# Four side jobs of a later pair of blocks computed in the low-rank mixture stage instead of the grouped attention stage

**Profiler page.** The page is one execution under the profiler, slowest core; times in us unless marked ns, Lnnn a source line. Parts: engine busy times, 40 slices in busy tenths (PEclk is TensorE's granted clock), DMA queues, the critical chain, the costliest instruction groups (busy, mean ns, idle before and its releaser), DMA issues.

```text
span 1613.6 us, 16568 instructions
## 1 busy us (share of the span) xinstructions
PE 1459.9 (90%) x5279; PEld 787.1 (49%) x5290; DVE 1202.7 (75%) x1962; ACT 888.2 (55%) x1602; POOL 372.1 (23%) x239
## 2 busy tenths in 40 slices
PE   5889999999899999988999999768887888999998
PEld 2444565586344444444555555333233333477776
DVE  7796785574566377598898988686999999656655
ACT  6455475465233033369787878577865533344443
POOL 1002332250111011000000000030589866023332
PEclk9999999999899999999999999988999999999999
DMA  4001981540400000212120213002000000111110
GB/s 137 1 1 68 345 307 58 123 62 1 157 0 0 17 0 1 80 56 56 43 65 22 79 21 103 22 1 85 0 1 1 0 1 0 56 44 50 51 45 27
DMA packets 45942, 88.18 MB, mean 55 GB/s; under 512 B 10208, under 2 KB 27552, under 8 KB 43552
## 3 DMA queue, kind: packets, MB, share of 16 engines
q1 hardware_dynamic: 40768, 61.42, 13.1%
q0 software_dynamic: 5088, 25.69, 4.5%
HBM read 70.44 MB, written 7.22 MB: 48 GB/s over the span
## 4 chain that ended last, share of the span: by engine, by line
PE 34%; DVE 9%; ACT 6%; issue 4%; POOL 4%; PEldq 0%; DMA 0%; POOLq 0%; DVEq 0%; SPq 0%; ACTq 0%; PEld 0%
PE bank L159 25%; PE bank L3288 3%; POOL s_bu L3183 3%; DVE s_bu L3003 2%; PE bank L2528 2%; PE bank L2504 1%; DVE s_bu L2998 1%; PE bank L3214 1%; DVE g_p L2175 1%; PE bank L2515 1%; DVE g_th L2194 1%; POOL q_t L2751 1%; ACT g_p L2341 0%; PE bank L2503 0%; PEldq L147 0%
## 5 line engine op out<-in xcount | busy, mean ns | idle before, releaser
L3183 POOL TENSOR_TENSOR s_bu<-s_rep,s_du 128x1024 f32<-128x1024 f32 x64 | 150.5, 2356 | 88.7 <-ACT s_rep L3051 52.7
L2998 DVE TENSOR_TENSOR_SCAN s_bu<-bank,s_bu 128x1024 f32<-128x1024 f32 x64 | 146.1, 2282 | 4.7 <-POOL s_bu L3183 2.9
L159 PE MATMUL bank<-e_xs,e_wsp 128*128 128x512 f32 x528 | 127.8, 391 | 0.7 <-issue 0.7
L3288 PE MATMUL bank<-s_bu,ident 128*128 128x512 f32 x256 | 123.0, 603 | 0.7 <-DVE s_dl L2955 0.2
L2751 POOL TENSOR_TENSOR q_t<-q_t,q_g 128x704 f32<-128x704 f32 x8 | 13.8, 1719 | 426.1 <-ACT q_t L2796 426.1
L3067 ACT ACTIVATE bank<-s_dl,s_an 128x510 f32<-128x510 f32 x128 | 82.8, 683 | 53.1 <-DVE s_bu L2998 53.1
L159 PEld LDWEIGHTS bank<-e_xs,e_wsp 128*128 128x128 f32 x528 | 99.1, 188 | 22.8 <-issue 1.9
L159 PE MATMUL bank<-r_am,r_b 128*128 128x512 f32 x240 | 106.0, 592 | 1.4 <-DVE r_am L1795 1.4
L1861 ACT ACTIVATE r_sl<-bank 128x512 f32<-128x512 f32 x28 | 16.7, 597 | 128.7 <-PE bank L159 128.7
L159 PE MATMUL bank<-conditioned,g_wqk 128*128 128x512 f32 x160 | 79.9, 625 | 8.0 <-ACT g_th L2366 7.8
L3398 DVE TENSOR_TENSOR e_s<-e_s,bank 128x512 f32<-128x512 f32 (+1 forms) x50 | 34.3, 686 | 68.8 <-ACT e_s L3530 68.8
(11 more groups left out here) (533 smaller groups left out, 3551.2 us busy)
## 6 DMA issues: line engine op xcount, KB each, us to landing
g_turn<-g_q SPq DMA_DIRECT2D x64, 128.0 KB, 2.3
e_wgu<-in_e_gu SPq DMA_DIRECT2D x22, 256.0 KB, 2.7
b_vw<-b_values SPq DMA_DIRECT2D x48, 64.0 KB, 3.4
e_wd<-in_e_down SPq DMA_DIRECT2D x22, 128.0 KB, 2.6
r_w<-in_r_w SPq DMA_DIRECT2D x3, 896.0 KB, 9.3
g_wqk<-in_g_qk SPq DMA_DIRECT2D x4, 640.0 KB, 4.2
g_wgv<-in_g_gv SPq DMA_DIRECT2D x4, 640.0 KB, 3.9
g_wo<-in_g_wo SPq DMA_DIRECT2D x4, 512.0 KB, 3.4
```

What stands on the lines that cost most here:

```text
L159: last = e.matmul(out, lhs, rhs, start=start and n == 0, stop=stop and n == len(pairs) - 1, skip_group_check=True)
L2998: e.tensor_tensor_scan(b, flat(k.pairs[n % 2][:, :, :]), b, 0.0, ALU.mult, ALU.add).then_inc(k["s_scanned"].up(), 1)
L3183: e.tensor_tensor(m.bu[n % m.NBU][:, :, :], m.rep[:, 2 * np:2 * np + 2, :], m.du[:, et, half(h)].unsqueeze(1).to_broadcast([P, 2, HALF]), ...
L3288: summed = e.matmul(banks[6][:, :], k.ident[:, :], m.bu[(n - 1) % m.NBU][:, i, :], start=np == 0 and i == 0, stop=np == m.NP - 1 and i == ...
```

**Old kernel.**

| | before |
|---|---|
| time, median of 3 | 1616.33 us |
| the profiled execution's own time | 1614.88 us |
| span of the profile | 1613.6 us |
| TensorE busy | 1459.9 us, 90% |
| VectorE busy | 1202.7 us, 75% |
| ScalarE busy | 888.2 us, 55% |
| GpSimd busy | 372.1 us, 23% |
| mean granted TensorE clock | 0.972 of full |

**Reference program.**

```python
def factor(k, v, w, u, tf):                     # k = v = the side input, (B, T, C)
    ek = exp(min(k, 30)); ekv = ek * v
    decay = exp(-exp(w)) * (0.5 + 0.5 * tf)
    nf, df = scan(a -> a * decay + ekv), scan(b -> b * decay + ek)          # forward over T
    nb, db = the same two sums in reverse                                    # backward over T
    euk = exp(min(u + k, 30))
    num, den = nf + nb - ekv + euk * v, df + db - ek + euk
    return num / max(den, 1e-8) * (0.8 + 0.2 * tf)

x_in = sigmoid(x) * factor_l                    # for each of the eight blocks l = 0..7
# block 3: mixture of 8 experts, 2 chosen per token, one base matrix pair and a low-rank part per expert
# block 4: attention with 16 query heads in 4 groups and an output gate
```

**Change tried.** The side jobs of blocks 6 and 7 are taken out of the grouped attention. Each half of the mixture now holds four jobs: those of blocks 4 and 5 in the first half, those of blocks 6 and 7 in the second. Eight side operations stand ahead of each half's first mask multiplication, two behind each unit of the first expert and eleven behind each unit of the second. The two late factors find no room in SBUF during the mixture, so each of their four tiles is multiplied in place, stored to a DRAM tensor, and loaded back at the start of the grouped attention (block 6) and behind its first swaps (block 7). ScalarE's side steps follow the same numbers. In the mixture, the multiplication that closes a job now stands behind the third batch row of the next job's scans, where it stood behind the second.

```diff
...
 SBUF = 229344
 EPS = {2.0 ** -23: 0, 1e-6: 1, 1e-5: 2, 1.0: 3, -ROUND: 4, 2.0 ** -23 * 1e-6: 5, ROUND: 6}
 SLOT = (0, 1, 0, 1, 0, 1, 2, 0)
+LATE = 6, 7
 def half(h):
...
         self.backward_at = self.base
         self.nb = [b(f"wkv_nb{i}", [P, TOK]) for i in range(2)]
         self.db = [b(f"wkv_db{i}", [P, TOK]) for i in range(2)]
+        self.late = nc.dram_tensor("late_factors", [2, CT, P, TOK], F32).ap()
         self.high = self.base
         self.ahead = SBUF - 4 * (CT + TT) * 8
...
         nb, db = k.nb[j % 2], k.db[j % 2]
         if j:
             e.wait_ge(*k["wkv_num"].at(j))
+        if l == LATE[1]:
+            e.wait_ge(*k[f"late_stored{j % 2}"].at(16))
         e.tensor_scalar(k.euk[:, :], k.kv[:, ct, :], k.vcol("cond_u", l * CT + ct), 30.0, ALU.add, ALU.min).then_inc(k["wkv_exponent"].up(), 1)
         yield
         for b in range(NB):
...
     j = 2 * l + ct - 2
     e.wait_ge(*k["wkv_inverse"].at(j + 1))
     e.wait_ge(*k["wkv_num"].at(j + 1))
-    e.tensor_tensor(k.factors[SLOT[l]][:, ct, :], k.nb[j % 2][:, :], k.db[j % 2][:, :], ALU.mult).then_inc(k["factor_ready"].up(), 1)
+    if l in LATE:
+        e.tensor_tensor(k.nb[j % 2][:, :], k.nb[j % 2][:, :], k.db[j % 2][:, :], ALU.mult).then_inc(k["late_factor"].up(), 1)
+    else:
+        e.tensor_tensor(k.factors[SLOT[l]][:, ct, :], k.nb[j % 2][:, :], k.db[j % 2][:, :], ALU.mult).then_inc(k["factor_ready"].up(), 1)
 def wkv_exp(k, e, j):
...
 def condition_vector(k, e, l, h):
-    e.wait_ge(*k["factor_ready"].at(2 * l))
+    if l in LATE:
+        e.wait_ge(*k[f"load_factor{l}"].at(16))
+    else:
+        e.wait_ge(*k["factor_ready"].at(2 * l))
     e.wait_ge(*k["sigmoid"].at(2 * l + h + 1))
     e.tensor_tensor(k.XC[:, :, half(h)], k.XC[:, :, half(h)], k.factors[SLOT[l]][:, :, half(h)], ALU.mult).then_inc(k["conditioned"].up(), 1)
...
     FT = F // P
     DOWN = (4, 5), (2, 3)
+    SIDE = 8, 2, 11
     SELX, LOW, SEL = [((0, 1), (6, 7)), ((2, 3), (6, 7))], [((4, 5), (2, 3)), ((6, 7), (4, 5))], [(6, 7), (2, 3)]
     def __init__(self, k):
...
         e.dma_start(a[:, :, :], d[name]).then_inc(k["load_r_up"].up(16), 16)
     for a, name in ((m.a2, "r_a2"), (m.b2, "r_b2"), (m.w2, "r_w2")):
         e.dma_start(a[:, :, :], d[name]).then_inc(k["load_r_down"].up(16), 16)
+
+
+def lora_late_sync(k, e):
+
+    for l in LATE:
+        for ct in range(CT):
+            j = 2 * l + ct - 2
+            e.wait_ge(*k["late_factor"].at(j - 2 * LATE[0] + 3))
+            e.dma_start(k.late[l - LATE[0], ct], k.nb[j % 2][:, :]).then_inc(k[f"late_stored{j % 2}"].up(16), 16)
+
+
+def late_factor_sync(k, e, l):
+    e.dma_start(k.factors[SLOT[l]][:, :, :], k.late[l - LATE[0]].rearrange("c p t -> p c t")).then_inc(k[f"load_factor{l}"].up(16), 16)
 def lora_vector(k, e):
...
         e.tensor_copy(m.rows3[0:18, half(h)], banks[6 + h][0:18, :]).then_inc(k["r_rows_high"].up(), 1)
     units = m.order()
     for h in range(NH):
-        background = wkv_vector(k, e, [(4 + h, 0), (4 + h, 1)])
+        background = wkv_vector(k, e, [(4 + 2 * h, 0), (4 + 2 * h, 1), (5 + 2 * h, 0), (5 + 2 * h, 1)], 2)
+        step(background, m.SIDE[0])
         for c in range(CT):
             e.wait_ge(*k["r_spread_out"].at(6 * h + 2 * c + 2))
             if h:
...
             if x == 0:
                 e.wait_ge(*k["r_spread_out"].at(6 * h + 6))
             e.tensor_tensor(m.y[i][ft % 3][:, :], m.sl[i][:, :], m.rwb[:, i, :], ALU.mult).then_inc(k["r_weighted"].up(), 1)
-            step(background, 4)
+            step(background, m.SIDE[1 + i])
             if h and x == 8:
                 grouped_centre(k, e, 0)
         e.wait_ge(*k["r_second"].at(14 * h + 14))
...
         e.wait_ge(*k["r_rows_high"].at(h + 1))
         e.copy(m.rows[:, half(h)], banks[6 + h][0:18, :]).then_inc(k["r_rows_kept"].up(), 1)
     for h in range(NH):
-        background = wkv_scalar(k, e, [(4 + h, 0), (4 + h, 1)])
+        background = wkv_scalar(k, e, [(4 + 2 * h, 0), (4 + 2 * h, 1), (5 + 2 * h, 0), (5 + 2 * h, 1)])
         if h:
             e.wait_ge(*k["r_low_sum"].at(2))
         for c in range(CT):
...
             if before:
                 e.wait_ge(*k["r_weighted"].at(14 * h + before[-1] + 1))
             e.activation(m.sl[i][:, :], banks[2 * (ft % 2)][:, :], ACT.Silu).then_inc(k["r_gate"].up(), 1)
-            if x:
-                step(background, 4)
+            step(background, m.SIDE[1 + units[x - 1][1]] if x else m.SIDE[0])
         run_out(background)
...
         e.dma_start(a[:, :], d[name]).then_inc(k["load_g"].up(16), 16)
     for i in range(2):
         quantised_chunk(k, e, i)
+    for i in range(2):
+        e.wait_ge(*k[f"late_stored{i}"].at(32))
+    late_factor_sync(k, e, 6)
+    e.wait_ge(*k["conditioned"].at(10))
     for g in range(m.KV):
+        if g == 1:
+            late_factor_sync(k, e, 7)
         if g:
             grouped_swap_sync(k, e, 2 * g - 2)
             grouped_swap_sync(k, e, 2 * g - 1)
...
 def grouped_vector(k, e):
     m = k.grouped
-    background = wkv_vector(k, e, [(6, 0), (6, 1), (7, 0), (7, 1)])
     e.wait_ge(*k["load_g"].at(48))
     for i in range(2):
         grouped_shift(k, e, i)
...
                 grouped_inverse(k, e, now, 6)
             if s == 5 and n in (0, 1, 3, 5, 6):
                 quantised_greatest(k, e, (0, 1, 3, 5, 6).index(n))
-            if new is not None and s < 6:
-                step(background, 2)
-    grouped_last_vector(k, e, background)
-
-
-def grouped_last_vector(k, e, background):
+    grouped_last_vector(k, e)
+
+
+def grouped_last_vector(k, e):
     a = k.grouped.STEPS - 1
     l = a - 1
...
     grouped_gate(k, e, a, 1, 0)
     grouped_gate(k, e, a, 1, 1)
     quantised_weights(k, e, 2)
-    run_out(background)
     arrive(k, e)
     grouped_add(k, e, a, 0)
     condition_vector(k, e, 5, 0)
...
 def grouped_scalar(k, e):
     m = k.grouped
-    background = wkv_scalar(k, e, [(6, 0), (6, 1), (7, 0), (7, 1)], True)
     for n in range(m.PASSES - 2):
         new, now, old = grouped_pieces(m, n)
         for s in range(m.UNITS):
...
                     if now is not None:
                         grouped_turned_out(k, e, now, 0, 1)
                 grouped_log(k, e, new)
-                if n % 2:
-                    step(background, 1)
                 grouped_root(k, e, new, 0, 2)
                 if old is None:
                     grouped_tanh(k, e, new, 2)
                 grouped_root(k, e, new, 2, m.R + 1)
-                if n % 2:
-                    step(background, 1)
             if s == 6 and now is not None:
                 grouped_normal(k, e, now, 5)
             if s == 7 and now is not None:
...
                 grouped_normal(k, e, now, 6)
             if new is not None and s < 5:
                 grouped_copy(k, e, new, s)
-            if new is not None and s < 6:
-                if n or s:
-                    step(background, 4 if n == 0 and s == 1 else 1 if s == 5 and n % 2 else 2)
     grouped_last_scalar(k, e)
-    run_out(background)
 def grouped_last_scalar(k, e):
...
     k.retire("b_")
     lora_sync(k, sync)
     grouped_ahead_sync(k, sync)
+    lora_late_sync(k, sync)
     lora_tensor(k, tensor)
     lora_vector(k, vector)
     lora_scalar(k, scalar)
```

**After the run.** Change in run time: +2.2%.

The changed kernel takes 1653.06 us (median of 4 runs, 1651.79 to 1654.69) against 1615.43 us for the kernel before on the same chip: a ratio of 1.0225, 95% interval 1.0201 to 1.0248. It is 37.6 us slower, and the time lies above the forecast range, which ended at 1645.

A forecast was written before the change was run, and what follows sets the result against it. The prediction took TensorE to bound both the mixture and the grouped attention. Its terms, 6 + 8 + 5 + 3 + 6 - 12, gave 16 us more, 1632 us, with a range of 1617 to 1645 us.

The forecast's parts named there:

- That it would be slower: Whole kernel: TensorE bounds attention and mixture, so added mixture work outweighs its attention gaps; 16 us more, chance 0.70 of over 0.5% slower.
- 12 us off in the attention: Grouped attention: TensorE gives back only its gaps, 7 us at the start, 4 in the body, 1 at the end.
- 14 us (8 and 6) at the two ends: Ends of the mixture's halves: work behind the last unit delays the low-rank sum, costing 8 us first half, 6 second.
- 8 us for the eight operations ahead of the masks: Ahead of each mixture half's masks: TensorE waits for the eight operations, 3 us in the first half, 5 in the second.
- 6 us in the body of the units: Mixture's body: VectorE operations exceed the free time and ScalarE's Ln and Exp precede urgent gates, 3 us a half.

**Why the prediction was wrong.**

The main cause of the loss is the side work at the end of each half of the mixture, above all its order. The last two units there are both second-expert units whose gates (ScalarE's Silu) come 2.7 us apart, and each carries the long list of side operations, eleven and nine. VectorE runs them in program order ahead of the last product and ahead of the low-rank sum, for which TensorE waits; the sum moved from 7.7 to 22.2 us behind the last gate. The two ends together cost 29.0 us of the 37.6. With these 20 operations put behind the sum and their number unchanged, the kernel took 1628.4 us instead of 1653.1 us. By the traces that gives back all of the 14.6 us at the first end and 6.5 of the 14.4 at the second; the other 7.9 are the amount of the work and not its place, as the 20 operations must be done ahead of the fence to the attention in either order, and TensorE stood for 8.1 us there.

- **That it would be slower, because TensorE bounds both stages and can give back only its gaps in the attention: right.** Four jobs left the attention; in its middle VectorE fell from 70.9 to 59.5 us busy in 80, and TensorE could gain no more than its gaps.
- **12 us off in the attention: right.** By the two traces it was 12.6 us. With the late jobs left out altogether it was 15.2 us by the traces, and 16.8 by the times; what lies between the two traces is put down to the loads of the late factors ahead of the first swaps, for which VectorE waited 9.6 us instead of 4.8 and which were not in the sum.
- **14 us (8 and 6) at the two ends, as the delay of nine operations behind the last unit: this step failed.** It measured 14.6 and 14.4 us. The nine alone delay the sum by 7.2 us, as with only these put behind it the sum came 15.0 us behind the first half's last gate instead of 22.2; the price was right for what was counted. What was left out were the eleven operations of the unit ahead. Everywhere else the next gate comes 8.5 to 11.5 us behind the gate of the unit with eleven; at the end it comes after 2.7 us. In the first half they delay the sum by another 7.3 us, with a stall of TensorE of 5.3 us. In the second half their place is worth almost nothing once the nine are behind the sum (28.7 us from the last gate to the second residual add, and 28.5 with the eleven behind it too); there they count as work ahead of the fence, the 7.9 us above. The 2.7 us themselves are partly ScalarE's doing: before the change the two gates stood 6.9 us apart, and now a Ln and two Exp with their table loads hold the first of them back, so that it comes 7.6 us behind the gate ahead of it and not 3.4. What that adds to the 7.3 us no run shows.
- **8 us for the eight operations ahead of the masks: near.** They measured 3.0 us in the first half and 3.5 in the second, and another 2.7 through the clock, as said below. Without them the stretch from the router's logits to the first gate was 31.0 us, against 34.7 and 35.9 with them, and the second half's masks ended 8.2 us behind the residual add, against 11.7.
- **6 us in the body of the units: right in size.** It measured 3.4 and 2.9 us. In the trace it is ScalarE's Ln and Exp between two gates: table load, Ln, table load, Exp, the next job's Exp and the table load back, 7 us between a gate at 488.2 and the next at 495.8, where the same two stood 4.3 us apart before the change. That this causes it is read from the trace; no run took it away by itself.
- **The clock was left out.** At the first end's stalls the granted clock was 0.70 and right behind them 0.65 of full, and matmuls ran in part at the lower of the two levels, 1.2 instead of 2.4 GHz. The piece behind the first sum grew by 3.0 us, 2.6 of it in 14 matmuls. With the 20 operations behind the sum both stalls were gone and the clock was 1.00. The piece ahead of the second half's first gate grew by 2.7 us, and that belongs to the eight operations ahead of the masks: TensorE waited 4.87 us for the masks, where it was 1.38, and the clock behind that was 0.57 instead of 1.00. This piece stayed long (6.3 us) with the 20 operations put behind the sum, and was 3.8 us again, as before the change, only when the eight were taken away as well.
- **2.3 us stand ahead of all changed code.** The mark that opens the mixture lay at 408.1 us before and 410.4 after, and at 408.3 in a variant whose code up to there is that of after, so this varies from execution to execution.

The terms as measured: 29.0 (ends) + 6.5 (ahead of the masks) + 6.3 (bodies) + 5.7 (clock) + 2.3 (start) - 12.6 (attention) = 37.2 us, beside 37.6 by the times.

The windows at the first half's end, after the change and then with the 20 operations behind the sum, show stall and clock together (length, TensorE, its weight loads, VectorE, ScalarE, GpSimd, clock, DMA share, GB/s). The last row of the first fence is the stretch behind the second half's masks, and the row by itself is the same stretch before the change:

```profile
535.00:555.00 20.00, 9.29 (x17) 3.59 (x18) 17.35 (x21) 4.74 (x6) 1.58 (x1) 0.70 0.00 0
555.00:562.00 7.00, 7.00 (x11) 2.79 (x11) 0.00 (x0) 0.71 (x2) 0.00 (x0) 0.65 0.00 0
588.50:595.00 6.50, 6.42 (x9) 2.84 (x10) 0.03 (x1) 0.00 (x0) 0.00 (x0) 0.57 0.01 3
```

```profile
535.00:555.00 20.00, 20.00 (x50) 8.49 (x49) 18.45 (x25) 5.29 (x8) 0.00 (x0) 1.00 0.00 0
555.00:562.00 7.00, 7.00 (x17) 3.04 (x16) 4.14 (x6) 3.81 (x4) 0.00 (x0) 1.00 0.00 0
```

```profile
558.70:562.50 3.80, 3.71 (x9) 1.80 (x10) 0.04 (x1) 0.00 (x0) 0.00 (x0) 1.00 0.44 162
```

From 535 to 555 us VectorE is as busy with the 20 operations behind the sum (18.45 us) as ahead of it (17.35); only what stands ahead of what TensorE waits for differs.

The Trainium skill, Perfetto Trace Analysis, Tensor Engine Instruction (MATMUL, LD_WEIGHTS), says that ScalarE, VectorE and GpSimd are strict first-in, first-out, while TensorE may pull weight loads ahead. For VectorE the trace agrees: the last gate was done at 530.7 and VectorE took it up at 537.3, behind everything issued ahead of it.

**What to carry to other kernels.**

Side work that is dealt out by a fixed count per unit must be checked at both ends of the loop, where the rhythm of the units breaks: list for each unit the time to the next thing that another engine waits for, on every engine that takes part, and put the remainder behind the value on the path, not ahead of it. An engine that is 75% busy on average may have its free time in long waits outside the loop: here 20 operations were free behind the sum of the first half, and cost 14.6 us ahead of it. Such a place is not free without end: at the second half's end the same 20 cost 7.9 us behind the sum, because the fence comes next, and with 28 operations left for that place, one of them waiting 7.3 us for ScalarE, the kernel took 1641.8 us instead of 1628.4. Work taken off an engine that is not the bottleneck is worth only the gaps it caused, here 12.6 us, while VectorE's busy time in the attention fell by 66 us (321.0 to 254.7).

**What the runs showed of the hardware.**

**A switch of ScalarE's function costs the table load and little else here.** In the changed kernel's first half (line, engine, operation, count, busy and mean ns, idle before):

```profile
L244 ACT ACT_TABLE_LOAD x4 | 5.1, 1283 | 0.1
L250 ACT ACT_TABLE_LOAD x4 | 5.1, 1283 | 0.1
```

The load begun at 488.84 was followed by Ln at 490.13, 1.29 us later. The Trainium skill, ScalarE: Activation LUTs, What ACT_TABLE_LOAD costs, gives 1283 ns for the load, which agrees, and 2.66 us in all with a drain; the trace shows no such drain, and the measurement decides.
**A scan beside an addition on GpSimd takes 1.69 us instead of 0.66.** The addition ran from 454.16 to 455.74, and VectorE's scan began at 454.60:

```profile
454.60 1.69 DVE L189 TENSOR_TENSOR_SCAN wkv_nf<-ekv,decay 128x255 f32<-128x255 f32 x1
456.21 0.66 DVE L192 TENSOR_TENSOR_SCAN wkv_nb<-decay,ekv 128x256 f32<-128x256 f32 x1
```

In the changed kernel one scan is that long (1.69 to 1.71 us) beside each of the 14 additions. Before the change it was six scans (1.69 to 1.76 us), and four elementwise operations of 1024 elements took 2.1 to 2.2 us instead of 1.2 there. The addition itself takes 1.58 us, and 1.26 where nothing of VectorE runs beside it. The Trainium skill, SBUF — State Buffer, SBUF: two separate sides, says that a VectorE operation with two SBUF inputs and a GpSimd operation that reads SBUF exclude each other for the whole instruction; the trace agrees, as the scan ends 0.55 us behind the addition.
